# The inverse root of three layer norms: a root on ScalarE and a reciprocal on VectorE, or one power on GpSimd

## What was changed

ScalarE's root of the variance plus epsilon (`deviation`) and VectorE's reciprocal are taken out. VectorE adds epsilon to the variance instead, and GpSimd raises the sum to the power of -0.5, with a tile of constants as the exponent. For norms 1 and 2 the addition stands at the end of the statistics, so that of norm 2 moves from the start of an iteration to the end of the one before. On GpSimd the power of norm 3 stands ahead of its four writes at the end of an iteration, that of norm 2 first in the next iteration, drain or finish, and that of norm 1 behind the first square.

```diff
+        minus_half = sb("minus_half", [P, TG])
...
+            def inverse_root(n, g):
+
+                ve, rs = norm_sb[n][2], norm_sb[n][3]
+                pool.wait_ge(var_made[n], g + 1)
+                if n == 3:
+                    pool.wait_ge(xn_made[3], g * TG + 1)
+                else:
+                    pool.wait_ge(xn_made[n], g * TG + 1)
+                nc.gpsimd.tensor_tensor(rs[:, :], ve[:, :], minus_half[:, :], ALU.pow).then_inc(rstd_made[n], 1)
+
             def norm3(g):
 
+                inverse_root(3, g)
                 pool.wait_ge(rstd_made[3], g + 2)
...
             def iteration(gA, gB, gC):
                 A, Bs = gA is not None, gB is not None
+                if gC is not None:
+                    inverse_root(2, gC)
                 for q in range(TG):
                     if A:
                         square(gA, 2 * q)
+                        if Bs and q == 0:
+                            inverse_root(1, gB)
                         square(gA, 2 * q + 1)
...
             def drain(gB, gC):
+                inverse_root(2, gC)
+                inverse_root(1, gB)
                 for t in (2, 3):
                     keys(gB, t)
                     values2(gB, t)
                 norm3(gC)
 
-            groups(iteration, drain, norm3, pool)
+            def finish(gC):
+                inverse_root(2, gC)
+                norm3(gC)
+
+            groups(iteration, drain, finish, pool)
...
-            def deviation(n, g):
-
-                act.wait_ge(mv_made[n], g * TG + TG)
-                act.wait_ge(rstd_made[n], g + 1)
-                nc.scalar.activation(norm_sb[n][2][:, :], norm_sb[n][1][:, :, 1], ACT.Sqrt,
-                                     bias=eps_col[:, :]).then_inc(dev_made[n], 1)
...
-                dve.wait_ge(dev_made[n], g + 1)
                 if n == 3:
                     dve.wait_ge(xn_made[3], g * TG + 1)
                 for t in range(TG):
                     dve.wait_ge(st_made[n], g * TG + t + 1)
                     dve.nop(nofuse=True)
                     nc.vector.bn_aggr(mv[:, t, :], st[:, t, :]).then_inc(mv_made[n], 1)
+                if n != 3:
+                    inverse(n, g)
 
             def inverse(n, g):
 
-                st, mv, ln, rs = norm_sb[n]
-                dve.wait_ge(dev_made[n], g + 2)
+                st, mv, ve, rs = norm_sb[n]
+                dve.wait_ge(mv_made[n], g * TG + TG)
                 if n == 3 and not first(g):
                     dve.wait_ge(xn_made[3], g * TG + 1)
-                nc.vector.reciprocal(rs[:, :], ln[:, :]).then_inc(rstd_made[n], 1)
+                nc.vector.tensor_scalar(ve[:, :], mv[:, :, 1], EPS, None, ALU.add).then_inc(var_made[n], 1)
 
             def normalise(n, g, r, xn):
-                st, mv, ln, rs = norm_sb[n]
-                inverse(n, g)
+                st, mv, ve, rs = norm_sb[n]
                 dve.wait_ge(rstd_made[n], g + 2)
```

More of the change, by code:

```diff
@@ L143, in decoder_layer @@
         norm_sb = {n: (sb(f"st{n}", [P, TG, 6]), sb(f"mv{n}", [P, TG, 2]),
-                       sb(f"ln{n}", [P, TG]), sb(f"rstd{n}", [P, TG])) for n in (1, 2, 3)}
+                       sb(f"ve{n}", [P, TG]), sb(f"rstd{n}", [P, TG])) for n in (1, 2, 3)}
+        minus_half = sb("minus_half", [P, TG])
         bank = [stack.enter_context(nc.psum_tensor(f"bank{n}", [P, 512], F32)) for n in range(8)]
@@ L171, in decoder_layer @@
         mv_made = {n: sem(f"mv_made{n}") for n in (1, 2, 3)}
-        dev_made = {n: sem(f"dev_made{n}") for n in (1, 2, 3)}
+        var_made = {n: sem(f"var_made{n}") for n in (1, 2, 3)}
         rstd_made = {n: sem(f"rstd_made{n}") for n in (1, 2, 3)}
@@ L195, in decoder_layer @@
         split_step, b2_step, bp_step = sem("split_step"), sem("b2_step"), sem("bp_step")
-        eps_col = sb("eps_col", [P, 1])
         PREP = ["x0", "vec", "mask", "wp", "rw", "bias"] + [f"x{g}" for g in range(1, GROUPS)] + \
@@ L207, in decoder_layer @@
         SMALL = 8
-        DVE_CONSTS = 14
+        DVE_CONSTS = 13
         ROUTE = 5
@@ L302, in step @@
                 pool.wait_ge(pool_step, steps[0])
+            step(nc.gpsimd.memset(minus_half[:, :], -0.5))
             step(nc.gpsimd.memset(ident[:, :], 0.0))
@@ L819, in _ @@
         def _(act):
-            head_start(act, silu_made, pT_made, dev_made[1], dev_made[2], dev_made[3])
+            head_start(act, silu_made, pT_made)
             row = lambda v: v.rearrange("(a n) -> a n", a=1)
@@ L911, in iteration @@
                     x2_copied(gC)
-                if Bs:
-                    deviation(1, gB)
                 if A:
@@ L988, in iteration @@
                     attn_copied(gB)
-                    deviation(2, gB)
-                if C:
-                    deviation(3, gC)
             def drain(gB, gC):
@@ L1066, in _ @@
             nc.vector.memset(cf_part[:, :, E * PART * PART:E * PART * PART + PART], 1.0).then_inc(dve_const, 1)
-            nc.vector.memset(eps_col[:, :], EPS).then_inc(dve_const, 1)
             nc.vector.memset(three[:, :], 0.0).then_inc(dve_const, 1)
-            dve.wait_ge(dve_const, 9)
+            dve.wait_ge(dve_const, 8)
             nc.vector.memset(three[0:PART, :], 1.0).then_inc(dve_const, 1)
@@ L1074, in _ @@
             nc.vector.memset(q_buf[:, :, :].rearrange("p c (s k) -> p (c s) k", k=PAD)[:, :, 0], 0.0).then_inc(dve_const, 1)
-            dve.wait_ge(dve_const, 11)
+            dve.wait_ge(dve_const, 10)
             nc.vector.memset(pads(restart[:, :]), GSTART).then_inc(dve_const, 1)
```

## The program it belongs to

```python
def _layernorm(x, axis=-1, eps=1e-05):
    m = jnp.mean(x, axis=axis, keepdims=True)
    v = jnp.var(x, axis=axis, keepdims=True)
    return (x - m) / jnp.sqrt(v + eps)
...
x = _layernorm(x + _L0_attn_ref(x, ...), axis=-1)           # norm 1
x = _layernorm(x + _L0_xattn_ref(x, ctx_1024, ...), axis=-1)  # norm 2
x = _layernorm(x + _L0_ffn_ref(x, ...), axis=-1)            # norm 3
```

## Baseline

| | before |
|---|---|
| median time | 421.95 us |
| the profiled execution, its span | 420.6 us |
| PE busy | 321.6 us (76%) |
| DVE busy | 303.7 us (72%) |
| ACT busy | 188.7 us (45%) |
| POOL busy | 117.3 us (28%) |
| engines in the chain that ended last | PE 41%, DVE 34%, issue 17%, ACT 5%, POOL 1% |

### Its profile

One profiled execution on the slowest core, in us unless ns is written; L12 is line 12 of the kernel. 1 busy time (PEld: TensorE's weight loads), 2 busy tenths in 40 slices (PEclk: granted clock), 3 DMA queues, 4 the chain that ended last, 5 costly groups with the idle time before them and its releaser, 6 DMA issues.

```text
span 420.6 us, 4931 instructions
## 1 busy us (share of the span) xinstructions
PE 321.6 (76%) x1474; PEld 163.4 (39%) x1474; DVE 303.7 (72%) x650; ACT 188.7 (45%) x283; POOL 117.3 (28%) x133
## 2 busy tenths in 40 slices
PE   2976637678664798796968989878699777988581
PEld 1432303222333544223337543243286313657341
DVE  2399995494979967959998759798979474353541
ACT  1582803441745036528573073575730483512360
POOL 7211493045006200440143122511250340000302
PEclk9996957896995599959976999888958995558698
DMA  7990000000000000000000000000000000000000
GB/s 232 247 193 1 2 0 1 0 0 0 2 1 0 2 0 1 0 2 1 2 1 2 0 25 0 0 0 0 0 0 0 25 1 2 0 2 0 26 2 26
DMA packets 15455, 8.35 MB, mean 20 GB/s; under 512 B 1733, under 2 KB 15436, under 8 KB 15436
## 3 DMA queue, kind: packets, MB, share of 16 engines
q1 hardware_dynamic: 15378, 8.11, 8.2%
q10 hardware_dynamic: 58, 0.01, 0.0%
HBM read 7.07 MB, written 1.05 MB: 19 GB/s over the span
## 4 chain that ended last, share of the span: by engine, by line
PE 41%; DVE 34%; issue 17%; ACT 5%; DMA 1%; POOL 1%; DVEq 0%; ACTq 0%; POOLq 0%
PE bank L447 12%; DVE h_buf L1125 7%; PE bank L493 6%; DVE q_buf L1137 5%; DVE q_buf L1133 5%; PE bank L461 5%; PE bank L614 4%; PE bank L503 3%; PE bank L516 3%; DVE smax L1148 3%; DVE iv_buf L1118 2%; PE bank L488 2%; PE bank L572 1%; PE bank L525 1%; DMA vec_rows<-in_mask_BxS_fk_dram 1%
## 5 line engine op out<-in xcount | busy, mean ns | idle before, releaser
L447 PE MATMUL bank<-xT,waiv_sb 128*128 128x512 f32 (+1 forms) x192 | 103.1, 679 | 13.2 <-DVE iv_buf L1118 9.2
L342 POOL TENSOR_TENSOR q_buf<-a_buf 128x512 f32<-128x512 f32 x32 | 33.8, 1059 | 149.4 <-DVE a_buf L1115 143.6
L447 PEld LDWEIGHTS bank<-xT,waiv_sb 128*128 128x128 f32 x192 | 39.5, 218 | 70.7 <-issue 48.1
L358 POOL TENSOR_TENSOR kexp<-cT,kmask 128x1024 f32<-128x1024 f32 x16 | 36.1, 2259 | 51.0 <-PE bank L493 50.4
L1125 DVE TENSOR_TENSOR_SCAN h_buf<-a_buf,restart 128x520 f32<-128x520 f32 x32 | 48.7, 1535 | 0.0
L842 ACT ACTIVATE a_buf<-bank,vec 128x512 f32<-128x512 f32 x32 | 22.0, 688 | 55.2 <-PE bank L447 55.1
L461 PE MATMUL bank<-h_buf,wmix_sb 128*128 128x512 f32 x64 | 34.9, 677 | 12.2 <-DVE h_buf L1140 12.2
L1140 DVE TENSOR_TENSOR_SCAN h_buf<-a_buf,q_buf 128x520 f32<-128x520 f32 x32 | 41.1, 1283 | 1.1
L493 PE MATMUL bank<-kexp,x1T 64*64 64x512 f32 x128 | 41.4, 729 | 0.0
L350 POOL TENSOR_SCALAR r<-r,mv,rstd 128x128 f32<-128x128 f32 x16 | 12.7, 807 | 92.3 <-DVE rstd L1190 92.3
L1148 DVE TENSOR_REDUCE smax<-bank 128x8 f32<-128x512 f32 x32 | 21.7, 678 | 22.4 <-PE bank L493 22.4
(11 more groups left out here) (160 smaller groups left out, 466.9 us busy)
## 6 DMA issues: line engine op xcount, KB each, us to landing
ctx_key<-in_ctx_dram SPq DMA_DIRECT2D x2, 1024.0 KB, 13.0
waiv_sb<-in_L_attn_W_aiv_dram SPq DMA_DIRECT2D x4, 384.0 KB, 5.9
x_nat<-in_x_dram SPq DMA_DIRECT2D x4, 256.0 KB, 6.8
ctx_nat<-in_ctx_dram SPq DMA_DIRECT2D x4, 256.0 KB, 3.5
out_dram<-r SPq DMA_DIRECT2D x4, 256.0 KB, 2.3
wmix_sb<-in_L_attn_W_mix_dram SPq DMA_DIRECT2D x1, 512.0 KB, 6.2
w_sb<-in_L_ffn_rW_dram SPq DMA_DIRECT2D x2, 256.0 KB
wp_nat<-in_L_xattn_Wp_dram SPq DMA_DIRECT2D x1, 64.0 KB
```

The lines of the kernel that those rows point to most:

```text
L342: nc.gpsimd.tensor_tensor(seqs(q_buf, ct), seqs(a_buf, ct), seqs(a_buf, ct), ALU.mult).then_inc(a2_made, 1)
L358: nc.gpsimd.tensor_tensor(kexp[t % 2][:, :, :], cT[:, bass.ds(g * TG + t, 1), :].to_broadcast([P, HH, P]), kmask[:, :, None].to_broadcast( ...
L447: nc.tensor.matmul(z[:, :], waiv_sb[:, p, ct * P:(ct + 1) * P], xT[:, bass.ds(g * TOK, TOK)], start=True, stop=True).then_inc(ready, 1)
```

## Expected

The prediction took VectorE to bound the loop and a serial path the drain and finish. Terms of 4 + 4 + 0.3 - 1.3 - 1.2, about +5.8 on 421.95 us, gave a forecast of 427.5, range 423.5 to 432.

## On the chip

Run time went up by 3.3%.

The kernel after takes 435.95 us (median of two runs, 434.95 to 436.95) against 421.95 before: the ratio is 1.033, with a 95% interval of 1.024 to 1.041. It is slower by some 14 us, where 427.5 was forecast and the range ended at 432. The profiled execution has a span of 433.2 us against 420.6.

A forecast was written before the change was run, and what follows sets the result against it.

The forecast's parts named there:

- Where the change bites: Drain and finish, serial after the loop: each new second norm goes straight into the path; in the loop VectorE is nearly always busy.
- The length of the power: Four-column power on GpSimd, priced by no row: estimated 0.3 to 1.0 us, likeliest 0.5; a 64x8 select there costs 0.19.
- The two late starts: Second norm in drain and finish: VectorE waits behind norm 3's power and four writes, 3.7 to 4 us later, +4 each.
- TensorE's clock: Drain: the prediction says its matrix work hangs on the late normalising, but gives the clock no term or size.
- The drain's gain on ScalarE: Drain: the return to silu's table vanishes and ScalarE's queue moves up by 1.28 us, -1.3 in the sum.
- The loop's gain: Loop: two table loads vanish, only about 0.3 to 0.6 us left per iteration, three times, less a longer root; -1.2.
- The way to the other side: Loop: ScalarE's 2.9 us per iteration reach its end in full, three times, outweighing both late waits; 421 us, no separate chance.
- The last norm: Last norm, at the kernel's end: it pays perhaps 0.3 us, +0.3 in the sum.

## Looking back

### Why the prediction was wrong, and what in it was right

The main cause of the 14 us is order on GpSimd. In the drain and in the finish, the power of norm 2 stands behind the power and the four writes of norm 3, and VectorE, TensorE and ScalarE all wait for it. The gap from the last aggregation to the start of the second norm grew from 1.12 to 6.06 us in the drain and from 1.19 to 6.14 in the finish, 9.9 of the 12.6 us by which the profiled spans differ. With only the power of norm 2 moved ahead of those writes, and all twelve powers kept, the kernel took 426.1 us, 1.006 times the kernel before (0.997 to 1.015). And the kernel before, with no power in it but with VectorE made to wait for the writes of norm 3 at those two places, took 435.2 us. The length of the powers is the smaller part: with a multiplication of 0.21 us in each one's place the kernel still took 432.9 us. From the loop's last aggregation to the end the profiled executions took 95.2 us before, 108.4 after, 103.7 with the multiplications, and 97.9 with the power of norm 2 moved ahead.

- **Where the change bites** (the two starts behind the loop, not the loop): right. Of VectorE's 11.4 us of waiting for the power of norm 2, 11.0 stand at these two starts, and iteration 3's last aggregation began 0.6 us earlier than before.
- **The length of the power** (0.3 to 1.0 us, likeliest 0.5): too short. It takes 1.03 us for four columns, where a multiplication of the same shape takes 0.21; a select of 190 ns was no guide to it. Two powers stand in each late start.
- **The two late starts** (about 4 us each, because the power of norm 2 stands behind four writes): mechanism right, size too small by 0.9 us each. Measured +4.94 and +4.95. The forecast's own terms gave 3.7 for the drain, and two powers of 1.03 us where it had two of 0.5 are 1.1 of the 1.2 us that are missing. By the run with multiplications, a power's excess over a multiplication is 1.6 us of each late start.
- **TensorE's clock** (no term of the sum): this is the step that failed, and the largest thing missing from the sum. Behind 4.8 us of idle TensorE at the start of the drain the granted clock fell to 1.2 GHz, eight matmuls went from 1.05 to 1.72 us, and the stretch up to the first norm ran at a mean of 0.71 instead of 1.00. It grew by 3.1 us: 0.7 is the longer way to the root of norm 1 (1.69 us from the start of the aggregation to norm 1, instead of 0.95), which the sum didn't have either, and the rest, some 2.4 us, is the clock. With five matmuls put into the idle time the clock stayed at 1.00 and the stretch took 9.4 us instead of 11.9, so here the idle time was the cause of the fall. In the kernel before that was made to wait, with 3.2 us of idle time, the same stretch took 11.1 us instead of 8.8, at 0.69. The Trainium skill ("TensorE: Matmul & The Clock Gate", "What's actually happening") says that "the default state is throttled, and activity releases the throttle". The trace agrees in the fall, which came right behind the idle time. It is less simple in the release: later in the drain, before and after alike, TensorE worked for 32 us nearly without a break at 1.2 GHz, and there the measurement decides.
- **The drain's gain on ScalarE** (1.3 us, from a table load that vanishes): it did not arrive. The silu work began 2.0 us behind norm 1 instead of 3.4, as forecast, but then ScalarE waited 0.82 us for the last hidden matmul and 0.66 us for VectorE's routing step, and its first exponential came 9.0 us behind norm 1 in both kernels. The stretch of 56 us shrank by 0.2. What the step had left out are the waits ahead of the next instructions of the queue that was to move up.

This is ScalarE in that place, kernel before and then after, from the copy of x1 on (timeline):

```profile
336.91 0.60 ACT L876 ACTIVATE x1T<-bank 128x512 f32<-128x512 f32 x1 [1.78 <-PE bank L525]
337.52 1.28 ACT L1046 ACT_TABLE_LOAD   x1
338.82 2.53 ACT L1046 ACTIVATE hs<-bank,vec 128x512 f32<-128x512 f32 x4
...
344.39 1.13 ACT L855 ACTIVATE prob<-prob 128x512 f32<-128x512 f32 x2
```

```profile
344.36 0.60 ACT L891 ACTIVATE x1T<-bank 128x512 f32<-128x512 f32 x1 [5.50 <-PE bank L547]
344.85 1.84 ACT L1052 ACTIVATE hs<-bank,vec 128x512 f32<-128x512 f32 x3
347.52 0.68 ACT L1052 ACTIVATE hs<-bank,vec 64x512 f32<-64x512 f32 x1 [0.82 <-PE bank L594]
...
351.70 0.23 ACT L909 ACTIVATE rt<-rt 128x32 f32<-128x32 f32 x1 [0.66 <-DVE rt L1249]
351.84 1.13 ACT L877 ACTIVATE prob<-prob 128x512 f32<-128x512 f32 x2
```

- **The loop's gain** (1.2 us in all): not shown. It was 0.6 us in the profiled execution. The two table loads of each iteration vanished, but VectorE now waits 1.2 us for the power of norm 1, where it waited 0.4 to 0.7 us for ScalarE's root. The loop varies by more than this: in the profiled executions of four variants its last aggregation began between 324.5 and 328.3 us, and at 327.1 in the one whose loop is that of the kernel before (325.5). The way to the other side, in which ScalarE's 2.9 us per iteration would reach the loop's end in full, did not come about: that would be over 8 us. The Trainium skill ("ScalarE: Activation LUTs", "What ACT_TABLE_LOAD costs") gives about 1283 ns for a load and as much again and a little more for a drain with it, 2.66 us per switch. The load agrees with the rows here (1.28 us), and no such drain (idle time beside the load, not this kernel's stage of that name) is to be seen in them: in the kernel before, the copy ahead of the silu load at 337.52 ended at 337.51, and the silu began at 338.82, so the measured 1.28 us is what counts here.
- **The last norm** (+0.3 us): +0.8 from the aggregation to the first write, 1.08 to 1.85 us, the power again; the writes and the store behind them took 0.4 less.

In sum, the forecast had +8 for the late starts where +9.9 came, nothing for the clock where 2.4 came, nothing for the longer way to norm 1 in the drain where 0.7 came, -2.5 of gains where -0.9 came, and +0.3 for the end where +0.4 came: 5.8 against 12.6 in the profiled executions. The medians differ by 1.4 us more than these executions, and with two runs of each kernel that stays unexplained.

What stays open is where a low stretch of the clock falls, and so what it costs in the median of many runs. In the run with the matmuls in the pause, the rest of the drain took 58.4 us instead of 55.9, because the clock fell behind norm 1, and the kernel took 436.9 us. But the clock fell behind norm 1 also in the kernel with norm 2's power moved ahead, which has no pause at the drain's start (57.4 us), and in the kernel before that was made to wait (57.6). So it isn't shown that the filler moved the fall there, nor whether a filler pays.

### What to carry to other kernels

When a short step on the path is moved to another engine, look at what stands ahead of it in that engine's queue at every place, the turns out of a loop above all: 3.1 us of writes that nobody waited for became a wait of three engines, and one line's place in the queue decided about 10 us (435.95 against 426.1). Put the short step that others wait for ahead of the long one that they don't. And price an idle stretch of TensorE with what it may do to the clock behind it. At the drain's start that was 0.9, 2.3 and 2.4 us in three executions, with 2.9, 3.2 and 4.8 us of idle time. It cost nothing in the finish: there too the clock was lower than before (0.79 instead of 0.83), but the work from norm 2 to the last aggregation took 20.6 us instead of 20.5.

### What the runs showed of the hardware that was not expected

- A power on GpSimd takes 1.03 us for 128x4, a multiplication of the same tiles 0.21 us; the same engine does 512 columns of a product in 1.06 us.
- The kernel before, changed only by two waits of 3.3 and 3.5 us, became 12.1 us slower, nearly twice the waits. Its mean granted clock over the profiled span was 0.795 instead of 0.825. Of the excess over the waits, 2.3 us stand right behind the first; for the rest, a link to the waits isn't shown.
- Keeping TensorE busy through a pause did hold its clock at 1.00 there. The clock then fell some 11 us later, behind an idle time of 2.88 us at which it had not fallen in the kernel after.
- In the drain of the kernel before, TensorE worked at 1.2 GHz from 350 to 382 us, nearly without a break, before the clock rose again.
